# Four graph layers on eight cores: an early read of the adjacency, and row sums, constants, folding and fine halves in new places

### What is the reference?

```python
h = relu(layernorm(x)); x = x + L0(h, adj)   # five small groups in nodes 0 to 24
h = relu(layernorm(x)); x = x + L1(h, adj)
h = relu(layernorm(x)); x = x + L2(h, adj)
h = relu(layernorm(x)); x = x + L3(h, adj)

# L1: agg = eps*h + adj@h;  u = agg@W1 + b1            (1024 x 512)
#     out = silu(rmsnorm(u)*w) @ W2 + b2
# L2: xn = layernorm(h)*gamma + beta;  A = s_out * adj * s_in (degrees ** -0.5)
#     out = softplus(xn@W_self + (xn - A@xn)@W_neigh)
# L3: out = relu(norm_adj @ (h@W.T + b))
# x: (8, 1024, 128), adj: (8, 1024, 1024), all float32
```

### What was edited?

GpSimd issues a small read at the start. The two bias rows and gamma and beta are loaded by ScalarE's queue ahead of its first work, no longer by SyncE's after the tiles, and are prepared early. The folding of gamma into the weights and the row sums, in two parts, go between the first hidden products. Layer 0's copy goes to ScalarE and its sum becomes three additions. The fine parts of tiles 0, 1, 2, 6 and 7 are made elsewhere, and the products with them (a2_fine) are apart from the others (a2_main).

```diff
 # SyncE: the loads of b1in and gb_row go
 # GpSimd
+gp.dma_start(touch[:, :], t_in["adjT"].rearrange("(j p) n -> j p n", p=P)[:, 0, 0:P]).then_inc(touched, 16)
 pool.wait_ge(const_ready, 1)
...
 biased(3)
+pool.wait_ge(touched, 16)
 # ScalarE
 act.dma_start(eps1[:, :], ...)
+act.dma_start(b1in[0:LOROW + 1:LOROW, 0:HID], t_in["L1_gnn_b1"].partition_broadcast(2)).then_inc(bias_in, 16)
+act.dma_start(b1in[0:LOROW + 1:LOROW, HID:], t_in["rows"][HID:HID + D].partition_broadcast(2)).then_inc(bias_in, 16)
+act.dma_start(gb_row[:, :], t_in["rows"][HID + D:HID + 3 * D].partition_broadcast(1)).then_inc(l2_in, 16)
...
+act.wait_ge(bias_in, 32)
+act.wait_ge(b1_clear, 1)
+a(b1hi[LOROW:, :], b1in[LOROW:, :], ACT.Copy).then_inc(b1_hi, 1)
+a(b1R[0:1, :], b1in[0:1, :], ACT.Copy).then_inc(b1_done, 1)
 act.wait_ge(ln1_shift, 1)
 for k in EARLY:
     relu1(k)
...
-for j in (3, 4, 5, 2, 6):
+split_hi(3)
+split_hi(4)
+act.wait_ge(l0_s2, 1)
+a(s20[0:N0, 0:HB, :]..., turn[0:N0, :], ACT.Copy)
+a(s20[0:N0, HB, :], mlp[0:N0, 0:D], ACT.Copy).then_inc(l0_s2c, 1)
+for j in (5, 2, 6):
     split_hi(j)
 # VectorE, in order
 ln1_moments(EARLY, 0)
+dve.wait_ge(b1_hi, 1)
+dve.wait_ge(b1_done, 1)
+v.tensor_tensor(b1R[LOROW:LOROW + 1, :], b1in[LOROW:, :], b1hi[LOROW:, :].bitcast(F32), ALU.subtract).then_inc(b1_done, 1)
 ln1_shift_of(EARLY, 0)
...
+# gb, wn's last column and fold are made here, after epsI
...
-v.tensor_reduce(x[0:N0, 0:D], o0[:].rearrange("m g d -> m d g"), AX.X, ALU.add).then_inc(x_ready, 1)
+v.tensor_tensor(o0[:, 0:3, :], o0[:, 0:3, :], o0[:, 3:G0 + 1, :], ALU.add).then_inc(l0_summed, 1)
+v.tensor_tensor(o0[:, 0, :], o0[:, 0, :], o0[:, 1, :], ALU.add).then_inc(l0_summed, 1)
+v.tensor_tensor(x[0:N0, 0:D], o0[:, 0, :], o0[:, 2, :], ALU.add).then_inc(x_ready, 1)
...
-add_tile(2)
 add_tile(3)
+add_tile(4)
+add_tile(5)
-for g in range(2): aggL of half g
+agg_low(0)
+add_tile(6)
+agg_low(1)
-add_tile(4)
 weigh(0)
 weigh(1)
-add_tile(5)
+split_lo(0)
+dve.wait_ge(fold_mm, 1)
+v.tensor_copy(wn[:, 0:D], acc2[1][:, P:P + D])
+v.tensor_copy(ws[:, :], acc2[1][:, P + D:P + 2 * D]).then_inc(ws_done, 1)
 weigh(2)
-add_tile(6)
 for k in range(NB + 1):
...
-    if k in (1, 2, 3):
-        split_lo(k - 1)
     if k in (5, 6):
-        split_lo(k + 1)
+        split_lo(k - 4)
...
+split_lo(6)
 v2_low(NB - 1)
+split_lo(7)
 # TensorE, in order
 layer0_bias()
+gamma_beta()
 keep_busy(turn, 7)
...
-a1_split(5)
+a1_split(5, (0,))
 eps_tile(0)
 a1_tile(0, 0)
+a1_split(5, (1,))
 a1_tile(0, 1)
-keep_busy(turn, 4)
 hidden(0)
 hidden(1)
-keep_busy(turn, 4)
+fold_weights()
+row_sums(range(0, ROWS_A))
 hidden(2)
-for s in range(1, NB):
-    hidden_turn(s - 1)
-    if s == 2: row_sums()
-    if s + 2 < NB: hidden(s + 2)
-    if 4 <= s < NB - 1: a2_tile(0, s - 4); xn_turn(s - 4)
-    if s == NB - 1: a2_tile(1, 0)
-    second(s - 1)
-    if s == 3: fold_weights()
+hidden_turn(0)
+second(0)
+hidden_turn(1)
+row_sums(range(ROWS_A, NB))
+hidden(3)
+second(1)
+hidden_turn(2)
+hidden(4)
+hidden(5)
+second(2)
+for k in range(3, NB):
+    hidden_turn(k)
+    if k + 3 < NB: hidden(k + 3)
+    if k >= 6: a2_main(0, k - 3)
+    second(k)
+    if k < 6: a2_main(0, k - 3)
+    xn_turn(k - 3)
+    if k == 3: a2_fine(0, [0], False)
+    if k == 6: a2_fine(0, [3], False); a2_main(1, 0)
+    if k == 7: a2_fine(0, [1, 4], False)
...
 xn_turn(7)
-a2_tile(0, 7)
-a2_tile(1, 3)
+a2_main(0, 7)
+a2_fine(0, [6, 7], True)
+a2_main(1, 4)
+a2_main(1, 5)
 neighbour_part(0)
 neighbour_part(1)
 self_part(3)
-for j in (4, 5, 6, 7): a2_tile(1, j)
+a2_main(1, 6)
+a2_main(1, 7)
+a2_fine(1, range(NB), True)
```

More of the change, by code:

```diff
@@ L44 @@
 HALVED = 2
+ROWS_A = NB // 2
 F32 = mybir.dt.float32
@@ L150, in build @@
         adj_in = [sem(f"adj_in_{j}") for j in range(NB)]
-        fold_done, fold_mm, ws_done = sem("fold_done"), sem("fold_mm"), sem("ws_done")
+        fold_done, fold_mm, ws_done, l0_summed = sem("fold_done"), sem("fold_mm"), sem("ws_done"), sem("l0_summed")
         col_set, sq_done, resid_done = sem("xn_col_set"), sem("sq_done"), sem("resid_done")
@@ L154, in build @@
         ones_ready, w1_hi, still_ready = sem("ones_ready"), sem("w1_hi"), sem("still_ready")
-        b1_clear, b1_done = sem("b1_clear"), sem("b1_done")
+        b1_clear, b1_hi, b1_done = sem("b1_clear"), sem("b1_hi"), sem("b1_done")
         b2_in, maf_ones, l0_biased = sem("b2_in"), sem("maf_ones"), sem("l0_h1_biased")
@@ L180, in build @@
         oT_copied, o_mm, o_done, o_relu, x3_done = (sem(s) for s in ("oT_copied", "o_mm", "o_done", "o_relu", "x3_done"))
-        stored = sem("stored")
+        stored, touched = sem("stored"), sem("touched")
+        touch = sb("touch", [NB, P])
         def blk(ap, k):
@@ L224, in _ @@
                 tile(j)
-            for row in (0, LOROW):
-                sp_.dma_start(b1in[row:row + 1, 0:HID], t_in["L1_gnn_b1"].partition_broadcast(1)).then_inc(bias_in, 16)
-                sp_.dma_start(b1in[row:row + 1, HID:], t_in["rows"][HID:HID + D].partition_broadcast(1)).then_inc(bias_in, 16)
             sp_.dma_start(wrms, t_in["rows"][0:HID].partition_broadcast(P)).then_inc(w_in, 16)
             sp_.dma_start(weights[:, :], t_in["weights"]).then_inc(w_in, 16)
-            sp_.dma_start(gb_row[:, :], t_in["rows"][HID + D:HID + 3 * D].partition_broadcast(1)).then_inc(l2_in, 16)
             sp_.dma_start(b3bc, t_in["rows"][HID + 3 * D:].partition_broadcast(P)).then_inc(l3_in, 16)
@@ L263, in a1_tile, with a1_split @@
                     last.then_inc(a1_mm, 1)
-            def a1_split(j):
+            def a1_split(j, gs=(0, 1)):
                 pe.wait_ge(lo_ready, LOWS.index(j) + 1)
                 pe.wait_ge(h1_hi, SPLIT.index(j) + 1)
-                for g in range(2):
+                for g in gs:
                     split_mm(acc1[g][:, :], blk(h1H, j), blk(h1L, j), half(adjH[:, j, :], g), half(adjL[:, j, :], g),
@@ L343, in hidden, with gamma_beta @@
                 mm(hid[s % 2][:, :], onesR[:, :], b1R[:, 0:HID], start=False, stop=True).then_inc(w1_mm, 1)
-            def row_sums():
+            def gamma_beta():
                 pe.wait_ge(l2_in, 16)
+                pe.wait_ge(ones_ready, 1)
                 for i in range(2):
@@ L350, in row_sums @@
                 last.then_inc(gb_mm, 1)
+            def row_sums(ks):
                 pe.wait_ge(summed_whole, NB - 1 - HALVED)
-                for k in range(NB):
-                    last = mm(acc2[1][:, k:k + 1], blk(rowsum, k), ones[:, 0:1], start=True, stop=True)
+                for k in ks:
+                    last = mm(acc2[0][:, k:k + 1], blk(rowsum, k), ones[:, 0:1], start=True, stop=True)
                 last.then_inc(rs_mm, 1)
@@ L382, in xn_turn, with a2_main, a2_fine @@
                     last.then_inc(xnT_mm, 1)
-            def a2_tile(g, j):
+            def a2_main(g, j):
                 pe.wait_ge(v2_hi, j + 1)
[L386 to L390, removed]
+                mm(acc2[g][:, :], blk(v2H, j), half(adjH[:, j, :], g), start=j == 0, stop=False)
+                pe.wait_ge(v2_lo, j + 1)
+                mm(acc2[g][:, :], blk(v2L, j), half(adjH[:, j, :], g), start=False, stop=False)
+            def a2_fine(g, js, last):
+                for j in js:
+                    pe.wait_ge(lo_ready, LOWS.index(j) + 1)
+                    pe.wait_ge(v2_hi, j + 1)
+                    done = mm(acc2[g][:, :], blk(v2H, j), half(adjL[:, j, :], g), start=False, stop=last and j == js[-1])
+                if last:
+                    done.then_inc(a2_mm, 1)
             def fold_weights():
                 pe.wait_ge(fold_done, 1)
+                pe.wait_ge(w_in, 32)
                 mm(acc2[1][:, P:P + D], fold[:, :], wneigh, start=True, stop=True)
@@ L465, in _ @@
             a1_split(3)
+            for k in LATE:
+                eps_tile(k)
             layer0_spread()
             a1_split(4)
-            for k in LATE:
-                eps_tile(k)
             for j in (6, 7):
@@ L472, in _ @@
                 a1_tile(j, 1)
-            a1_split(5)
+            a1_split(5, (0,))
             eps_tile(0)
             a1_tile(0, 0)
+            a1_split(5, (1,))
             a1_tile(0, 1)
-            keep_busy(turn, 4)
             hidden(0)
             hidden(1)
-            keep_busy(turn, 4)
+            fold_weights()
+            row_sums(range(0, ROWS_A))
             hidden(2)
-            for s in range(1, NB):
-                hidden_turn(s - 1)
[L484 to L491, removed]
-                    pe.wait_ge(ws_done, 1)
-                    a2_tile(1, 0)
-                second(s - 1)
-                if s == 3:
-                    fold_weights()
@@ L497, in _ @@
[L497 to L503, removed]
+            hidden_turn(0)
[10 more added lines that the diff above has]
+                hidden_turn(k)
+                if k + 3 < NB:
+                    hidden(k + 3)
+                if k >= 6:
+                    a2_main(0, k - 3)
+                second(k)
+                if k < 6:
```

(113 more changed lines are left out.)

### Where does the old version spend its time?

One profiled execution on the slowest core, in us unless ns is written; L12 is line 12 of the kernel. 1 busy time (PEld: TensorE's weight loads), 2 busy tenths in 40 slices (PEclk: granted clock), 3 DMA queues, 4 the chain that ended last, 5 costly groups with the idle time before them and its releaser, 6 DMA issues.

```text
span 98.1 us, 1594 instructions; the slowest of 8 cores (96.6 to 98.1 us)
## 1 busy us (share of the span) xinstructions
PE 88.6 (90%) x482; PEld 69.4 (71%) x482; DVE 73.5 (75%) x257; ACT 53.2 (54%) x122; POOL 28.6 (29%) x54
## 2 busy tenths in 40 slices
PE   4999999999999999999979789979999889679950
PEld 3677567967656778989949467868788569558930
DVE  5735783889979989842999999998529889943591
ACT  0650891799293379403783574327748896471210
POOL 0053400000230052251405239312200597487000
PEclk9999999999999999966999999999999999999997
DMA  2999999999920000000000000000000000000033
GB/s 51 179 273 302 330 301 364 328 339 207 165 102 0 0 0 3 0 0 0 7 0 0 0 0 3 0 0 0 7 0 0 0 0 0 0 7 3 0 107 107
DMA packets 4408, 7.81 MB, mean 80 GB/s; under 512 B 391, under 2 KB 2733, under 8 KB 4400
## 3 DMA queue, kind: packets, MB, share of 16 engines
q1 hardware_dynamic: 3704, 7.38, 26.4%
q10 hardware_dynamic: 696, 0.34, 1.3%
HBM read 7.19 MB, written 0.52 MB: 79 GB/s over the span
## 4 chain that ended last, share of the span: by engine, by line
PE 57%; DVE 26%; issue 6%; POOL 6%; ACT 4%; ACTq 0%
PE turn L248 11%; PE acc L261 9%; DVE adjL L729 6%; POOL rs L1111 5%; PE acc L252 5%; PE acc L255 5%; PE acc L253 4%; PE mlp L373 3%; DVE u L942 2%; PE hid L308 2%; PE acc L353 2%; PE turn L319 2%; DVE w L1057 2%; PE acc L276 2%; DVE v2L L929 2%
## 5 line engine op out<-in xcount | busy, mean ns | idle before, releaser
L252 PE MATMUL acc<-adjH,v2H 128*128 128x512 f32 (+1 forms) x46 | 18.0, 390 | 1.9 <-ACT v2H L612 1.8
L255 PE MATMUL acc<-adjH,v2L 128*128 128x512 f32 (+1 forms) x46 | 16.8, 366 | 1.3 <-DVE v2L L929 1.3
L253 PE MATMUL acc<-adjL,v2H 128*128 128x512 f32 (+1 forms) x46 | 16.3, 354 | 0.0
L1111 POOL TENSOR_TENSOR rs<-ve,power 128x2 f32<-128x2 f32 (+3 forms) x7 | 6.5, 927 | 27.0 <-DVE ve L764 18.0
L248 PE MATMUL turn<-still 128*128 128x512 f32 x30 | 11.4, 530 | 1.5 <-DVE still L779 1.5
L255 PEld LDWEIGHTS acc<-adjH,v2L 128*128 128x128 f32 x46 | 8.6, 188 | 4.6 <-DVE v2L L929 2.6
L252 PEld LDWEIGHTS acc<-adjH,v2H 128*128 128x128 f32 x46 | 8.7, 189 | 3.9 <-ACT v2H L612 2.2
L564 ACT ACTIVATE adjH<-raw 128x1024 fp32r<-128x1024 f32 x8 | 8.4, 1054 | 3.1 <-DMA raw<-in_adjT 3.1
L729 DVE TENSOR_TENSOR adjL<-raw,adjH 128x1024 fp32r<-128x1024 f32 x8 | 9.7, 1212 | 0.3 <-ACT adjH L564 0.3
L248 PEld LDWEIGHTS turn<-still 128*128 128x128 f32 x30 | 7.4, 256 | 3.5 <-DVE still L779 1.5
L373 PE MATMUL mlp<-weights,sT 128*128 128x128 f32 x64 | 9.7, 299 | 0.0
(11 more groups left out here) (191 smaller groups left out, 189.2 us busy)
## 6 DMA issues: line engine op xcount, KB each, us to landing
raw<-in_adjT SPq DMA_DIRECT2D x8, 512.0 KB, 13.5
w<-in_w SPq DMA_DIRECT2D x2, 640.0 KB, 10.6
weights<-in_weights SPq DMA_DIRECT2D x1, 448.0 KB, 16.3
out<-w SPq DMA_DIRECT2D x3, 128.0 KB, 1.9
x<-in_x ACTq DMA_DIRECT2D x1, 256.0 KB, 3.2
w<-in_L_gnn_W SPq DMA_DIRECT2D x1, 256.0 KB, 15.0
rows<-in_rows SPq DMA_DIRECT2D x1, 256.0 KB, 14.7
x<-in_x SPq DMA_DIRECT2D x1, 192.0 KB, 4.5
```

Source lines behind the costliest of these rows:

```text
L252: mm(dst, sH, mH, start=start, stop=False)
L253: mm(dst, sH, mL, start=False, stop=False)
L255: return mm(dst, sL, mH, start=False, stop=stop)
L1111: return gp.tensor_tensor(dst, src, power[0:dst.shape[0], 0:n], ALU.pow)
```

### How long did it take before?

| | |
|---|---|
| median of 3 runs | 101.19 us |
| profiled execution: its own time | 100.25 us |
| profiled execution: span of the slowest core | 98.1 us |
| spans of the 8 cores | 96.6 to 98.1 us |
| mean granted clock of the 8 cores | 0.975 to 0.996 |
| TensorE busy | 88.6 us (90%), 482 matmuls |
| VectorE busy | 73.5 us (75%) |
| ScalarE busy | 53.2 us (54%) |
| GpSimd busy | 28.6 us (29%) |

### What did the forecast say?

It took TensorE to bind without a gap up to 32 us, at a low clock from 39.8 to 45.8, then VectorE in the tile steps. 101.2 - 6.8 + 1.3 + 2.0 = 97.7 us, range 94.6 to 100.8.

### Did it help?

New time over old: 1.086, so slower.

The changed kernel takes 110.42 us (median of 4 runs, 109.56 to 111.81) against 101.44 us: 1.086 times the time before, 95% interval 1.072 to 1.099. That is 9 us slower, where 3.5 us faster was forecast. Medians here are over all executions of a kernel; ratios leave out those, on both sides, in which a die ran disturbed at a lower clock. Its profiled execution has a span of 108.5 us on the slowest core (106.0 to 108.5) and a mean granted clock of 0.953 to 0.968.

A forecast was written before the change was run, and what follows sets the result against it.

The forecast's parts named there:

- The tile steps: Steps from 46 to 55 us: three fine parts of 1.21 us leave VectorE; TensorE soon binds, so 2.8 us gained.
- The start: Bias loads behind the identity, landing at 10.2 us, delay VectorE's shift; TensorE waits for gamma and beta: 2.0 us lost.
- The earlier second product: Second product ahead of the next hidden product: tile 1's x1 from 45.88 to about 42.5, 3.3 us gained if clock holds.
- The late fine parts at the end: After the last normalised tile, 2.4 us of VectorE's fine parts precede the left half's last fine products: 1.3 us lost.
- The left half finished early: Left half of the first aggregation finished early and two sets of filler matmuls dropped: 0.7 us gained.
- The small read: GpSimd's 4 KB touching read at the start: no gain, since TensorE isn't waiting for adjacency tiles.
- The strongest way to the other side: Biases land near 12 us, TensorE idles over 3 us, its clock falls; with late fine parts 102.5 us; slower: chance 0.09.

### Why was the prediction wrong?

It forecast 97.7 us, 3.5 faster; the kernel took 110.4, 9 slower. The main causes are two orders of work: a ring through ScalarE's program in the tile steps, and two waits for small loads at the start. The start cost 5.2 us up to the first adjacency product, and the six tile steps took 4.2 us longer than before. With the high part of v2 moved to the head of ScalarE's step the kernel took 105.7 us, with both waits moved back 108.6, and with both edits it took 102.8 us in the median and 1.007 times the time before by the ratio (0.999 to 1.014), instead of 1.086.

- **The tile steps: the failed step.** The prediction took fine parts out of VectorE's steps and counted 2.8 us gained, up to where TensorE would bind, because VectorE was the busiest engine there. VectorE did have 3.2 us less to do between the sums of tile 1 and tile 7, yet the stretch grew from 20.9 to 25.1 us. The mean square of the tile three ahead had stood before the high part of v2 in ScalarE's program already; but the change put the high part of tile k - 3 in the place of that of tile k - 2. That closed a ring once for every tile and no longer for every two: weighting on VectorE, hidden product on TensorE, mean square and then high part on ScalarE, fine part and next weighting on VectorE, 4.5 us a turn, two turns. (That the shift by one tile closed it is read from the programs; no run put tile k - 2 back.) Behind them TensorE waited 1.9 us for another high part, and its clock fell to half: 1.6 of the 25.1 us are this fall. With the high part alone moved to the head of ScalarE's step, the clock stayed up, the stretch took 19.4 us and the kernel 105.7 us. The prediction added up work by engine and never followed which instruction stood ahead of which on ScalarE.
- **The start: right mechanism, too small.** It named both waits (bias rows ahead of the first shift, gamma and beta on TensorE) and charged 2.0 us for them. By its own landing at 10.2 us, with two copies of 0.7 and a subtraction of 0.8 us behind, the shift comes at 12.5 instead of 9.4, which is 3 us and not 2. The loads were in use only at 11.7 and 12.0 us, and the first adjacency product came 5.2 us late: 3.0 us of TensorE's wait, then seven fillers at half clock, 3.3 us for 1.8, and 0.7 more, mainly the products of gamma and beta themselves. The identity, by which it timed the biases, did land at 9.9 us; they were queued behind it and came 1.8 us later. The Trainium skill, "DMA: Bandwidth & Descriptors", section "Issuing engines are not separate DMA queues", says that DMAs of different engines run on the same 16 and interleave, so that another issuer saves only the time to issue. The trace agrees: from 9 to 12 us the DMA engines were busy to 0.97 at 311 GB/s, and the two loads of 1 KB took 7.9 and 7.2 us from issue to use.
- **What the start was worth.** With both waits moved away, the first adjacency product was back at 10.7 us but the kernel took 108.6 us, only 1.8 less (0.4 by the ratios). TensorE waited 1.80 us in the first hidden product for a low part that stood behind three row additions on VectorE; in the changed kernel this wait was 0.83 us, and the bias subtraction, put back ahead of the additions by the same edit, made up the difference. The prediction saw the row sums only as work moved into free time. Behind this wait the clock went to 1.2 GHz for 6 us and more on two cores, and four others lost clock earlier; spans were 101.6 us with the full clock and up to 106.8 without it. With the high part moved too and the additions put behind the low parts, the wait was gone, the clock stayed at 1.00 from 36 to 48 us on every core, and the kernel took 0.992 of the time before (0.988 to 0.995): that is what the whole change is worth with these orders put right.
- **The earlier second product: right in kind, smaller in size.** Tile 1's sum followed tile 0's by 4.1 us instead of 6.5, a gain of 2.4 of the 3.3 forecast. But 1.6 of the 2.4 are the clock, which no longer fell there: a core of the kernel before that kept its clock needed 4.9 us. The forecast had the clock as its condition, and nothing in it says why the clock would stay up.
- **The late fine parts at the end: the size near, the reason mostly another.** From tile 7's sum to the end of the second aggregation it took 11.9 us against 10.1, a loss of 1.8 where 1.3 was charged for waiting. TensorE waited only 0.34 us for a late fine part; it was busy 1.5 us longer, with 62 products in this stretch against 57. That the sum came near is partly luck.
- **The left half finished early, 0.7 us: there, but lost again at once.** From the first adjacency product to the first hidden product it took 21.6 us instead of 22.1, part of it at half clock, and 21.3 at full clock with both waits moved. Then came the wait of 0.83 us for the low part, where TensorE had not waited before: it was not the engine that set the time there. From the first hidden product to tile 0's sum 2.0 us were lost.
- **The small read: right.** Alone in the kernel before it gave 0.999 (0.995 to 1.003).

The strongest way to the other side was told with its time, 102.5 us, and its mechanism (late biases, TensorE idle, clock down) did happen; what it lacked was the ring.

### What carries over to other kernels?

Before counting work taken from the busiest engine as time gained, follow one turn of the loop through all engines' programs. An instruction that is ready but stands behind one that waits (here the high part of tile k - 3 behind the mean square of tile k + 3) can close a ring, and moving that one instruction took 4.8 us off. Don't put the wait for a small load ahead of critical work just because the load is issued early: here it was in use 8 us after its issue, and in its late place TensorE had never waited for it. Expect a repaired wait to give back little until the next wait behind it is gone too (1.8 us alone, 2.9 once the ring was open). With the wait for gamma and beta taken from ahead of the fillers, so that they ran before TensorE's wait and not after it, the kernel took 115.9 us instead of 110.4; this one run suggests that fillers belong behind a wait.

### What did the runs show of the hardware?

Two rows of bias, 1 KB in all, issued at 3.86 us in company with the big tiles, were in use only at 11.71 us. On the same queue 64 KB issued at 2.00 us took 7.9 us to land, and 256 KB issued at 0.76 us took 2.9. The size had little to do with it; the earliest load was the quickest.

A hole of 1.8 us in TensorE's work, the same on eight cores in one execution of the same program, was followed by the full clock on six cores and by 0.50 on two, from 36 to 42 us. By tile 0's sum one of the two was 3.3 us behind a core that kept its clock; with a second fall between 66 and 72 us it was 5.1 us of span. The low clock can also last: behind a wait of 4.1 us, TensorE worked on without a gap from 13.9 us and stayed at 0.50 until 26 us, in products of 25 columns between larger ones.

The Trainium skill, "TensorE: Matmul & The Clock Gate", section "What's actually happening", says that the default state is throttled and activity releases the throttle. The traces agree as far as four falls quoted here came in or behind waits of TensorE (3.0, 4.1, 1.9 and 1.8 us). The fall in the kernel before, at 42 us, came without a wait, behind 20 products of one column.
